# First feed-forward rewritten as an explicit pipeline over long rows, and two step orders of attention

**Trace summary.** The page is one execution under the profiler, slowest core; times in us unless marked ns, Lnnn a source line. Parts: engine busy times, 40 slices in busy tenths (PEclk is TensorE's granted clock), DMA queues, the critical chain, the costliest instruction groups (busy, mean ns, idle before and its releaser), DMA issues.

```text
span 1103.8 us, 14044 instructions
## 1 busy us (share of the span) xinstructions
PE 896.8 (81%) x4360; PEld 653.9 (59%) x4360; DVE 734.3 (67%) x1648; ACT 560.2 (51%) x1403; POOL 461.5 (42%) x398
## 2 busy tenths in 40 slices
PE   4888799999999999997444555699950899999898
PEld 2556578777877788765221334466630677777676
DVE  6783967688768775314677447688859666666554
ACT  2333455556555655757343434333317676667653
POOL 0104654475537453400444511599951345544100
PEclk9999899999999999999555567699965899999999
DMA  5100000000000000301300000200002000000001
GB/s 205 48 0 15 15 25 34 24 15 25 34 25 15 24 16 10 139 1 61 139 1 0 0 29 0 72 19 24 15 1 86 1 9 6 9 6 1 1 1 38
DMA packets 16076, 32.73 MB, mean 30 GB/s; under 512 B 6032, under 2 KB 9360, under 8 KB 14992
## 3 DMA queue, kind: packets, MB, share of 16 engines
q1 hardware_dynamic: 16016, 31.98, 8.7%
HBM read 30.93 MB, written 1.05 MB: 29 GB/s over the span
## 4 chain that ended last, share of the span: by engine, by line
PE 55%; DVE 17%; POOL 10%; issue 9%; ACT 6%; ACTq 1%; DVEq 1%; POOLq 0%; DMA 0%; SPq 0%
PE ps L1658 10%; PE ps L1938 5%; PE ps L1688 4%; PE ps L1651 4%; POOL ish L655 4%; PE ps L1715 4%; PE ps L1673 3%; PE ps L1973 3%; PE ps L2027 3%; PE ps L1692 2%; PE ps L1731 2%; PE ps L1702 2%; PE ps L1946 2%; PE ps L1953 2%; DVE df L1165 2%
## 5 line engine op out<-in xcount | busy, mean ns | idle before, releaser
L1658 PE MATMUL ps<-yhi,whi 128*128 128x512 f32 x192 | 90.5, 471 | 20.2 <-DVEq L1183 10.2
L1658 PE MATMUL ps<-yhi,wlo 128*128 128x512 f32 x192 | 78.3, 408 | 0.0
L1658 PE MATMUL ps<-ylo,whi 128*128 128x512 f32 x192 | 77.5, 404 | 0.0
L692 POOL TENSOR_TENSOR ish<-ish,tabs 128x512 f32<-128x512 f32 x28 | 35.6, 1270 | 88.7 <-DVE ish L1567 88.7
L547 POOL TENSOR_TENSOR rshq<-rshq,tabqs 128x512 f32<-128x512 f32 x16 | 20.6, 1288 | 119.7 <-DVE rshq L1182 119.7
L518 POOL TENSOR_TENSOR nf<-nf,nb 128x256 f32<-128x256 f32 x24 | 22.9, 954 | 104.7 <-DVE db L1139 104.7
L1673 PE MATMUL ps<-wo,ot 128*128 128x256 f32 x256 | 60.7, 380 | 0.7 <-ACT ot L782 0.7
L996 ACT ACTIVATE ps<-ps 128x384 f32<-128x384 f32 x64 | 25.6, 422 | 66.4 <-PE ps L1901 66.4
L777 ACT ACTIVATE pta<-ps 128x512 f32<-128x512 f32 x32 | 19.2, 600 | 74.4 <-PE ps L1702 74.4
L1165 DVE RECIPROCAL df<-df 128x256 f32<-128x256 f32 x32 | 56.1, 1753 | 1.1
L1053 ACT ACTIVATE pt<-ps 128x384 f32<-128x384 f32 x64 | 31.6, 495 | 49.5 <-PE ps L1946 49.5
(11 more groups left out here) (339 smaller groups left out, 2903.1 us busy)
## 6 DMA issues: line engine op xcount, KB each, us to landing
wst<-in_wset SPq DMA_DIRECT2D x16, 384.0 KB, 3.0
hw<-in_hw SPq DMA_DIRECT2D x1, 4608.0 KB, 14.3
ust<-in_w SPq DMA_DIRECT2D x3, 1024.0 KB, 5.0
wvst<-in_wv SPq DMA_DIRECT2D x4, 512.0 KB, 3.8
wo<-in_wo SPq DMA_DIRECT2D x8, 256.0 KB, 2.7
wtern<-in_w SPq DMA_DIRECT2D x2, 1024.0 KB, 5.8
wi<-in_wi SPq DMA_DIRECT2D x16, 128.0 KB, 2.1
kt<-in_kt SPq DMA_DIRECT2D x4, 256.0 KB, 4.5
```

The lines of the kernel that those rows point to most:

```text
L1658: last = pe.matmul(out_[:, :], wt[x][:, c, mt * P:(mt + 1) * P], yt[:, c, w * HALF:(w + 1) * HALF], start=(m == 0), stop=(m == 5))
```

**Timings so far.**

| What | Value |
|---|---|
| time, median of 3 runs | 1103.45 us (1101.25 to 1105.93) |
| profiled execution | 1105.61 us, span 1103.8 us |
| busy, share of span | TensorE 81%, VectorE 67%, ScalarE 51%, GpSimd 42% |
| first attention | until 517 us; from 150 us on TensorE is busy 351 of 367 us |
| first feed-forward | 517 to 642 us; of 517 to 545 TensorE is busy 10.01 us, of 545 to 610 27.57 us |
| second attention, last stretch 860 to 1040 us | TensorE 176.16, ScalarE 120.81, VectorE 118.99, GpSimd 79.72 us |
| ScalarE passes over 128x1024 in the feed-forward, mean | GELU 1.052, subtract and scale 1.240, quantise 1.147 us |
| VectorE: gating of a 128x256 row in the feed-forward, mean | 1.685 us |
| TensorE: 8 transposes of 128x128 bf16, 8 down products, 4 up products | 1.03, 1.89, 1.89 us |
| TensorE in the first attention: 4 fp32 products of 256 columns, full clock | 1.02 us |

**Computes.**

```python
x = x + L0_attn(gate(x, side), Wq, Wk, Wv, Wo)
x = x + L0_ffn(gate(x, side), w1, b1, gamma, beta, w2, b2)
x = x + L1_attn(gate(x, side), ...)
x = x + L1_ffn(gate(x, side), W_up, W_gate, W_down)

def activation_quant(x):            # one scale per token
    scale = 127.0 / clip(max(abs(x), -1), EPS)
    return clip(round(x * scale), -128, 127) / scale
def weight_quant(w):                # -1, 0, 1
    scale = 1.0 / clip(mean(abs(w)), EPS)
    return clip(round(w * scale), -1, 1) / scale
def bitlinear(x, w, b):
    return activation_quant(x) @ weight_quant(w).T + b
def L0_ffn(x, w1, b1, gamma, beta, w2, b2):   # 256 -> 1024 -> 256
    h = gelu(bitlinear(x, w1, b1))
    h = (h - mean(h)) * rsqrt(var(h) + EPS) * gamma + beta
    return bitlinear(h, w2, b2)
```

**Modification.** In the feed-forward each engine gets a written-out loop over tiles. Three long rows are in flight in place of two. The bias enters the accumulation of the up product as a diagonal matrix (1/scale) times the bias rows in fp32, so that the scale is applied inside GELU, which reads PSUM. Mean, rstd, gamma and beta are applied by two passes of VectorE; GpSimd keeps the inverse root and x plus bias. Both quantised rows stay fp32: they are transposed in fp32 with the rounding constant in them, and the copies out of PSUM take it off and make bf16. The latent products stand one to a tile. In the first attention the last value product is moved ahead of one projection in the first step of each pair, and the split of the value weights comes later than those of the other weights, on the loads too. In the second attention the transposes of a step come before the scores of the next one.

```diff
@@ -180,10 +180,9 @@
...
         y = [e(f"y{x}", [P, C]) for x in range(2)]
-        yq = [e(f"yq{x}", [P, C], BF16) for x in range(2)]
         yqt = [e(f"yqt{x}", [P, KC, P], BF16) for x in range(2)]
-        hb = [e(f"hb{x}", [P, F]) for x in range(2)]
-        hq = [e(f"hq{x}", [P, F], BF16) for x in range(2)]
+        hb = [e(f"hb{x}", [P, F]) for x in range(3)]
+        dg = [e(f"dg{x}", [P, P]) for x in range(2)]
         hqt = [e(f"hqt{x}", [P, NF, P], BF16) for x in range(2)]
...
@@ -261,10 +260,7 @@
...
         up_bank, gate_bank, down_bank = ps[0:2], ps[2:4], ps[4:6]
-        qturn = [ps[x][:, 0:C // 2].bitcast(BF16) for x in range(2)]
...
+        yq_turn, up_rows, row_turn, down_rows = ps[2], ps[3:5], ps[5:7], ps[7]
         fturn, fproj, fout = ps[0:2], ps[2:4], ps[4:6]
...
@@ -343,7 +338,7 @@
         FIRST_SUMS = ((ps[4], ps[5]), (ps[6], ps[7]))
-        LATENT = {2: (0,), 3: (1,), NT: (2, 3, 4, 5), NT + 1: (6, 7)}
+        LATENT = {i: (i - 3,) for i in range(3, 11)}
         def skewed(eng, body, chain=None, k=0):
@@ -433,12 +428,12 @@
...
                 weight_set(2 * p + 3)
+                if p < NP - 2:
+                    weight_set(2 * p + 4)
                 if p % 2 == 0 and p < NP - 2:
...
                     sp.dma_start(wvst[:, :, :], a["wv0"][p // 2 + 1]).then_inc(in_wv, 16)
-                if p < NP - 2:
-                    weight_set(2 * p + 4)
                 if p:
...
@@ -571,8 +566,6 @@
...
                             rope_sum(p + 1, 1, 1)
-                        if p % 2 == 0 and p < NP - 2:
-                            split_wv(p // 2 + 1)
                         if p == NP - 2:
...
@@ -584,25 +577,29 @@
...
                             split_w(2 * p + 4)
+                        if p % 2 == 0 and p < NP - 2:
+                            split_wv(p // 2 + 1)
                         if p + 1 < GATED:
...
             gp.wait_ge(in_e, 64)
-            def steps(t, x, on):
...
+            def x_plus_bias(t):
+                if t >= 2:
+                    gp.wait_ge(e_x2, t - 1)
+                gp.tensor_tensor(xb[t % 2][:, :], xtok[:, t, :], b2b[:, :], ALU.add).then_inc(e_xb, 1)
+            def inverse_root(t):
+                gp.wait_ge(e_ve, t + 1)
+                gp.tensor_tensor(sm[t % 4][:, 9:10], sm[t % 4][:, 8:9], half[:, 0:1], ALU.pow).then_inc(e_rstd, 1)
+            for i in range(NT + 1):
+                if i >= 1:
+                    inverse_root(i - 1)
+                if i < NT:
+                    x_plus_bias(i)
             gp.wait_ge(f_w, 1)
...
@@ -870,7 +867,8 @@
...
                                 evict(-1, kind, w)
-                        split_w(2)
+                            if kind == "kA":
+                                split_w(2)
                     if s in (0, 2) and p < GATED:
...
@@ -879,10 +877,10 @@
...
                         split_w(2 * p + 3)
-                    if s == 1 and p % 2 == 0 and p < NP - 2:
-                        split_wv(p // 2 + 1)
                     if s == 2 and p < NP - 2:
                         split_w(2 * p + 4)
+                    if s == 2 and p % 2 == 0 and p < NP - 2:
+                        split_wv(p // 2 + 1)
                     if p == NP - 2 and s in (1, 3):
...
@@ -901,38 +899,68 @@
...
                     act.activation(wvo[:, 2 * (n - 4):2 * (n - 4) + 2, :].rearrange("p a b -> p (a b)"), bank[:, :], ACT.Copy).then_inc(s_hwc, 1)
-            def steps(t, x, on):
...
+            def quantise(t):
+                act.wait_ge(e_scale, t + 1)
+                act.activation(y[t % 2][:, :], y[t % 2][:, :], ACT.Copy, bias=MAGIC, scale=sm[t % 4][:, 2:3]).then_inc(e_q, 1)
+            def diagonal(t):
+                act.wait_ge(e_inv, t + 1)
+                if t >= 2:
+                    act.wait_ge(e_h, t - 1)
+                act.activation(dg[t % 2][:, :], ident[:, :], ACT.Copy, scale=sm[t % 4][:, 4:5]).then_inc(e_dg, 1)
+            def turned_y(t):
+                act.wait_ge(e_qt, t + 1)
+                if t >= 2:
+                    act.wait_ge(e_h, t - 1)
+                act.activation(yqt[t % 2][:, :, :].rearrange("p a b -> p (a b)"), yq_turn[:, 0:C], ACT.Copy, bias=-MAGIC).then_inc(e_qtc, 1)
+            def gelu(t):
+                act.wait_ge(e_h, t + 1)
+                if t >= 3:
+                    for h in range(2):
+                        act.wait_ge(e_qt2[h], t - 2)
+                for n in range(2):
+                    last = act.activation(hb[t % 3][:, n * 512:(n + 1) * 512], up_rows[n][:, :], ACT.Gelu, scale=sm[t % 4][:, 3:4])
+                last.then_inc(e_gelu, 1)
+            def quantise_row(t):
+                act.wait_ge(e_scale2, t + 1)
+                act.activation(hb[t % 3][:, :], hb[t % 3][:, :], ACT.Copy, bias=MAGIC, scale=sm[t % 4][:, 18:19]).then_inc(e_q2, 1)
+            def turned_row(t, h):
+                act.wait_ge(e_qt2[h], t + 1)
+                if t >= 2:
+                    act.wait_ge(e_y2, t - 1)
+                act.activation(hqt[t % 2][:, 4 * h:4 * h + 4, :].rearrange("p a b -> p (a b)"), row_turn[h][:, :], ACT.Copy,
+                               bias=-MAGIC).then_inc(e_qtc2[h], 1)
+            for t in range(NT):
+                act.activation(sga[:, t, :], xtok[:, t, :], ACT.Tanh, scale=0.5).then_inc(e_sig, 1)
+            for i in range(NT + 3):
+                if 0 <= i - 1 < NT:
+                    gelu(i - 1)
+                if 0 <= i - 2 < NT:
+                    quantise_row(i - 2)
+                if i < NT:
+                    quantise(i)
+                for h in range(2):
+                    if 0 <= i - 2 < NT:
+                        turned_row(i - 2, h)
+                if i < NT:
+                    diagonal(i)
+                    turned_y(i)
+                for n in LATENT.get(i, ()):
+                    latent_copy(n)
+                if i == NT:
                     act.wait_ge(in_f, 16 * 7)
                     act.activation(wfhi[:, :, :], wfst[:, :, :], ACT.Copy).then_inc(f_w, 1)
-                if on(0):
...
             barrier(act, 2)
...
@@ -1374,49 +1402,59 @@
...
                                                 fac.rearrange("p l t n -> p l (t n)"), ALU.add, ALU.mult)
-            def steps(t, x, on):
...
+            def first_row(t):
+                dve.wait_ge(e_sig, t + 1)
+                if t >= 2:
+                    dve.wait_ge(e_qt, t - 1)
+                ch.did(gated(y[t % 2][:, :], sga[:, t, :], t, 0, t // 2))
+            def first_scale(t):
+                ch.wait()
+                quant_scale(y[t % 2][:, :], sm[t % 4], 0, e_scale)
+                ch.step(dve.tensor_scalar(sm[t % 4][:, 3:4], sm[t % 4][:, 1:2], wmean[:, 0:1], None, ALU.mult))
+                dve.reciprocal(sm[t % 4][:, 4:5], sm[t % 4][:, 3:4]).then_inc(e_inv, 1)
+            def statistics(t):
+                s_, row = sm[t % 4], hb[t % 3]
+                dve.wait_ge(e_gelu, t + 1)
+                for n in range(2):
+                    ch.did(dve.bn_stats(s_[:, 32 + 6 * n:38 + 6 * n], row[:, n * 512:(n + 1) * 512]))
+                ch.wait()
+                ch.step(dve.bn_aggr(s_[:, 6:8], s_[:, 32:44]))
+                dve.tensor_scalar(s_[:, 8:9], s_[:, 7:8], 1e-5, None, ALU.add).then_inc(e_ve, 1)
+                ch.did(dve.scalar_tensor_tensor(row[:, :], row[:, :], s_[:, 6:7], gamb[:, :], ALU.subtract, ALU.mult))
+            def normed(t):
+                s_, row = sm[t % 4], hb[t % 3]
+                dve.wait_ge(e_rstd, t + 1)
+                ch.wait()
+                ch.step(dve.scalar_tensor_tensor(row[:, :], row[:, :], s_[:, 9:10], betb[:, :], ALU.mult, ALU.add))
+                quant_scale(row[:, :], s_, 16, e_scale2)
+                ch.did(dve.tensor_scalar(s_[:, 19:20], s_[:, 17:18], wmean[:, 1:2], None, ALU.mult))
+            def add_down(t):
+                dve.wait_ge(e_y2, t + 1)
+                dve.wait_ge(e_xb, t + 1)
+                ch.wait()
+                dve.scalar_tensor_tensor(xtok[:, t, :], down_rows[:, 0:C], sm[t % 4][:, 19:20], xb[t % 2][:, :],
+                                         ALU.mult, ALU.add).then_inc(e_x2, 1)
+            for i in range(NT + 4):
+                if 0 <= i - 3 < NT:
+                    add_down(i - 3)
+                if i < NT:
+                    first_row(i)
+                if 0 <= i - 2 < NT:
+                    normed(i - 2)
+                if i < NT:
+                    first_scale(i)
+                if 0 <= i - 1 < NT:
+                    statistics(i - 1)
             barrier(dve, 2)
...
@@ -1784,10 +1822,17 @@
...
                         output(p, s - 1)
-                    for c in todo[1:-1]:
-                        project(p, *c)
-                    if t:
+                    if s == 0 and t:
+                        for c in todo[1:-2]:
+                            project(p, *c)
                         pv(t)
+                        for c in todo[-2:-1]:
+                            project(p, *c)
```

(112 more changed lines are left out.)

**After the run.** Faster: a run takes 3.1% less time than it did.

The changed kernel takes 1069.05 us in the median against 1103.89 us for the kernel before in the same runs: the ratio is 0.9686, with a 95% interval of 0.9664 to 0.9708. The profiled executions have spans of 1103.8 and 1067.3 us. The stages are as follows. The two feed-forwards and the last stretch begin with the first tanh on ScalarE, the second attention with its first score product.

What follows compares the result with a forecast made beforehand. It took the latency of one feed-forward tile's chain as the bound: 15 us from six tiles, 8.2 and about 4 at the end, less 1 for filling, about 26, plus perhaps 2 in the first attention; 1076 us, between 1066 and 1089.

Steps and rivals of the forecast that it cites:

- The stage and the sign: Whole kernel: the gain comes mainly in the feed-forward; faster by over 0.5% was given 0.95, slower 0.02.
- The sum for the feed-forward: Feed-forward: full tiles, end of the stage and filling together save about 26 us.
- the ring: Feed-forward: transposes, down, bias, up, GELU and quantise were expected to bind, at about 10.4 us a tile.
- TensorE at half clock: Feed-forward tile: transposes about 2.3 us, down 1.9, bias 1.7, up 1.9, latent products 1 to 2.
- the bias product at 1.7 us: Feed-forward, TensorE: the product that adds the bias takes 1.7 us of a tile at half clock.
- mostly in a gap: Feed-forward, TensorE: latent products of 1 to 2 us a tile run mostly in a gap.
- filling a loss of 1 us: Start of the feed-forward: filling the pipeline costs 1 us more, for the bias product.
- the end a gain of 12 us: End of the feed-forward: 8.2 us of latent products leave the chain, and the last tile's drain shortens by about 4 us.
- 2.5 us for each of six: Feed-forward, full tiles: six tiles save 2.5 us each, 15 us in all.
- 2 us to the first: First attention: moving one product and the splits into some 16 us of TensorE idle time may give back 2 us.
- nothing to the second: Second attention: TensorE-bound; transposes first leave probabilities about 3.3 us less, but no change expected, last pair unclear.
- GpSimd's passes stretch VectorE's gating: Feed-forward: taking out GpSimd passes of 2.35 and 2.67 us also removes the collisions that stretch the gating.

**Why the prediction was right, and where its steps were not.**

I forecast 1076 us, and the kernel takes 1069.05 us, 0.9686 of the time before (0.9664 to 0.9708). The stage and the sign were right. The sum for the feed-forward came out by terms that missed in both directions, and that is in part luck.

**Main cause.** The feed-forward went from 127.2 to 97.2 us, and by the traces the reason is that the written-out pipeline took VectorE off the ring, the chain of waits that closes on itself from tile to tile, and left TensorE as what sets the length of a tile. The VectorE LayerNorm pays only inside that pipeline. These are a steady tile of the kernel before and one of the changed kernel (us, busy of PE, PEld, DVE, ACT and POOL, granted clock, DMA share, GB/s):

```profile
565.25:578.21 12.96, 5.21 (x22) 2.38 (x22) 10.25 (x19) 5.24 (x7) 6.26 (x4) 0.51 0.01 2
561.12:572.16 11.04, 8.12 (x41) 5.96 (x42) 7.88 (x17) 4.93 (x11) 2.36 (x2) 0.85 0.00 1
```

In the kernel before VectorE is busy 10.25 of 12.96 us, and its two longest waits, 1.22 and 0.92 us, are for ScalarE passes that work on what VectorE has just handed over (in brackets the wait and what ended it):

```profile
578.21 1.29 DVE L1396 BATCH_NORM_STATS2 sm<-hb 128x6 f32<-128x512 f32 x2 [0.92 <-ACT hb L915]
583.64 1.52 DVE L1416 TENSOR_SCALAR hq<-hb 128x1024 bf16<-128x1024 f32 x1 [1.22 <-ACT hb L926]
```

Two parts of the change, crossed, give this table of stage spans and whole times:

| | LayerNorm on ScalarE and GpSimd | LayerNorm on VectorE |
|---|---|---|
| old order | 127.2 us (1103.89) | 134.0 us (1111.48) |
| new order | 110.4 us (1083.0) | 97.2 us (1069.05) |

Alone, the VectorE passes cost 6.8 us of the stage; the new order alone saves 16.8 us; in the new order the VectorE passes save 13.2 us more. "New order" here includes the diagonal bias product, the fp32 rows without bf16 passes, GELU out of PSUM and the spread latent products; only the latent products, six of the eight, were put back alone, and the changed kernel got faster by it. So the runs show that the 16.8 us belong to the written-out pipeline as a whole, and not what its single parts are worth. That the place of a step can weigh that much is shown: with ScalarE's mean-and-scale pass behind the copies of the latent products in place of ahead of them, the same work took 1113.74 us in place of 1083.0. The busy times fit with the VectorE passes not paying in the old order: with GpSimd's passes gone VectorE saves about 2.9 us a tile (gating 0.42 in place of 2.44 us, conversion to bf16 0.69 in place of 1.52), and its two new passes take 1.28 and 1.60 us.

**The ring.** I expected transposes, down, bias, up, GELU and quantise to bind, about 10.4 us a tile, for six tiles. The ring is right, the chain of waits runs along it. Its size, 11.4 us on the mean of four tiles, came out near by errors of opposite sign. I priced TensorE at half clock; the granted clock was 0.79 over the stage, and four up products took 1.03 us where they had taken 1.89. I priced the bias product at 1.7 us at half clock; it takes 1.72 us at full clock, and 1.97 to 2.72 us in the tiles of the changed kernel. And I put the latent products "mostly in a gap". That step failed: they stand on the ring, since TensorE runs one behind the up product and ScalarE's copy of it stands ahead of the next GELU in program order. At a granted clock of 1.00 a tile with one took 9.66 us, and tiles without one, with six of the eight moved to the end, 7.86 and 7.52 us: a latent product costs about 2 us a tile. The clock costs about as much again: tiles with one took 10.8 to 12.2 us at 0.71 to 0.85. With the six at the end the kernel took 1062.71 us in place of 1069.05, although that brings 8.4 us of products back onto the end of the chain; the feed-forward was 3.5 us shorter, and the rest of the 6.3 us lies ahead of it, in code that did not change.

**Filling and end.** I gave filling a loss of 1 us and the end a gain of 12 us. By the starts of the quantising pass, counted from the start of the stage, the third tile was 15.6 us earlier (36.2 in place of 51.8 us), the seventh 19.8 us, the end 30.0 us. So half of the gain came while the pipeline filled, where the kernel before took 16.4 and 15.2 us for its second and third tile, each with a latent product beside it, and the new one 9.5 without one and 9.7 with one. The first tile alone came 3.2 us earlier, and some 5.6 us are what the latent products added to those two tiles before, an estimate by the 12.98 us of a tile without one. The next four tiles gave only 4.2 us, where I had 2.5 us for each of six. The end gave 10.2 us. The sum for the stage, 26 us forecast and 30.0 measured, holds better than its terms.

**Three long rows.** The change gives the long rows three buffers, but three are never in flight: TensorE transposes the row of tile t - 2 ahead of the up product that GELU of tile t waits for. With two buffers the kernel took 1068.87 us, ratio 0.9691 (0.9661 to 0.972).

**Attentions.** I gave 2 us to the first and nothing to the second. With both orders put back the kernel took 1074.35 us, so they are worth about 5 us. TensorE's idle time ahead of the projections fell from 18.1 to 11.5 us in the first attention, and was 18.0 us with the orders put back; the 2 us for the first attention were too few by some 3 us, as far as single traces can tell the two attentions apart. In the second attention the transposes come first at no cost, as expected: 188.7 us before, 189.0 after, with TensorE busy 175.23 of 179.00 us in the stretch looked at.

**GpSimd and VectorE.** That GpSimd's passes stretch VectorE's gating was right. While a pass of 2.35 us over two SBUF operands runs on GpSimd, the gating of a 256-wide row takes 2.45 us; alone it takes 0.42. This is the timeline of the new order with the four LayerNorm steps on ScalarE and GpSimd:

```profile
570.82 2.35 POOL L601 TENSOR_TENSOR hb<-hb,gamb 128x1024 f32<-128x1024 f32 x1 [1.74 <-ACT hb L940]
571.00 2.46 DVE L1416 SCALAR_TENSOR_TENSOR y<-sga,gtok 128x256 f32<-128x256 f32 x1
...
573.25 2.41 POOL L602 TENSOR_TENSOR hb<-hb,betb 128x1024 f32<-128x1024 f32 x1
```

VectorE's operation ends 0.29 us after GpSimd's. The Trainium skill, page "SBUF — State Buffer", section "SBUF: two separate sides", says that the two engines share a port pair as an exclusive lock, "not a bandwidth split", and that a VectorE operation with two SBUF inputs needs it while a GpSimd operation reads SBUF. The trace agrees in the main: the gating, which has two SBUF inputs, outlasts the whole GpSimd pass. By that rule it would end 0.42 us after it, and it ends 0.29 us after.

**What to carry to other kernels.**

In a pipeline over several engines, the place of a step in each engine's program can cost more than the step: a pass of 1.23 us moved behind a waiting copy cost 30.7 us in all. Look along the ring for links that belong to no tile, such as a copy that waits for a filler product ahead of the next activation. Moving them to the end paid here; other places were not tried. Compare tiles only at the same granted clock: here it was worth as much as the filler product. Moving work to another engine is to be judged in the order in which it will run: the same two passes cost 6.8 us in the old order and saved 13.2 us in the new one.

**What the runs showed of the hardware.**

The collision of the engines goes both ways. GpSimd's inverse root of one column took 0.55 us in the kernel before, and 1.52 us in the changed one, where it fell beside VectorE's pass of 1.27 us over the long row:

```profile
562.89 1.27 DVE L1428 SCALAR_TENSOR_TENSOR hb<-hb,sm,gamb 128x1024 f32<-128x1024 f32 x1
...
563.06 1.52 POOL L596 TENSOR_TENSOR sm<-sm,half 128x1 f32<-128x1 f32 x1 [7.40 <-DVE sm L1427]
```

And VectorE's second pass took 1.51 us on the mean against 1.28 for the first. It took 1.56 us where GpSimd's addition of the bias to x began just ahead of it (566.53 and 566.88 us), and 1.28 us in the last tile, where no GpSimd operation ran. In the tiles whose chain runs through TensorE neither stands on the chain. With the latent products at the end and the clock at 1.00, VectorE's second pass stood on it, with 1.57 us, in one tile. The same conversion to bf16 of a 1024-wide row took 1.42 us on the mean on VectorE beside GpSimd's passes and 0.70 us without them.
